# Moving three turns among the steps of an attention pair

## The edit

The old output's turn moves from step 1 to step 2, that of the early maxima from step 3 to step 5, and that of the new output from step 5 to step 8. In the last pair the new output's turn stays in step 5. By `quarter(n, 2)` the four places in the ring come before units 6, 9, 14 and 21 of the round before the change and before units 6, 12, 21 and 32 after it. The calls `maxima(0, 0, TURNPLACES[2], ...)` and `turn_maxima(0, 0)` ahead of the pairs follow: pair 0's early turn comes after unit 20 instead of unit 13. Which of the banks 5, 6, 7 a unit or turn uses follows from the places too.

```diff
-LATETURN, OLDOUT, EARLYTURN, NEWOUT = 0, 1, 3, CLOSES[0] + 2
+LATETURN, OLDOUT, EARLYTURN, NEWOUT = 0, 2, 5, 8
...
                     if n == EARLYTURN and not last:
                         turn_maxima(pair + 1, 0)
-                    if n == NEWOUT:
+                    if n == (CLOSES[0] + 2 if last else NEWOUT):
                         turn_out(pair, 0)
```

## The program it belongs to

```python
c_kv = x @ W_kv_down
k_rope = _rotary_apply(c_kv @ W_k_rope, cos, sin)
k = (c_kv @ W_k_up).reshape(Bb, Tt, NH, HD)
v = (c_kv @ W_v_up).reshape(Bb, Tt, NH, HD)
q = (x @ W_q).reshape(Bb, Tt, NH, HD)
q_rope = _rotary_apply(x @ W_q_rope, cos, sin)
scores = jnp.einsum('bqhd,bkhd->bhqk', q, k)
scores = scores + jnp.einsum('bqr,bkr->bqk', q_rope, k_rope)[:, None]
scores = jnp.where(causal[None, None], -jnp.inf, scores / scale)
w = jax.nn.softmax(scores, axis=-1)
attn = jnp.einsum('bhqk,bkhd->bqhd', w, v).reshape(Bb, Tt, D_MODEL)
```

## Where the time went without the edit

| what | before |
|---|---|
| time, median of 3 runs | 555.93 us (555.92 to 560.0) |
| profiled execution | 558.29 us, span 556.6 us |
| PE busy | 516.7 us, 93% |
| DVE busy | 419.8 us, 75% |
| ACT busy | 256.1 us, 46% |
| PE's share of the chain that ended last | 76% |
| PE idle ahead of L1638 | 3.5 us, of which 2.2 until DMA Qst<-qn_d |

### Profiler output for the unedited kernel

The page is one execution under the profiler, slowest core; times in us unless marked ns, Lnnn a source line. Parts: engine busy times, 40 slices in busy tenths (PEclk is TensorE's granted clock), DMA queues, the critical chain, the costliest instruction groups (busy, mean ns, idle before and its releaser), DMA issues.

```text
span 556.6 us, 11051 instructions
## 1 busy us (share of the span) xinstructions
PE 516.7 (93%) x3522; PEld 330.3 (59%) x3522; DVE 419.8 (75%) x1425; ACT 256.1 (46%) x429; POOL 97.6 (18%) x215
## 2 busy tenths in 40 slices
PE   5979999987899899999999999999999786999995
PEld 2856777863356455555555555655545553676774
DVE  4885989874789687777778777778713968898874
ACT  1844222244533456665665556566577621222222
POOL 2210000011593113031221303121223110000000
PEclk8989999997999899999999999999999969999999
DMA  8895200000044001010100001010000340000002
GB/s 187 171 268 163 48 1 3 1 2 2 0 153 181 29 24 36 5 52 4 39 22 28 30 13 46 2 47 14 0 2 1 118 138 2 1 2 2 1 3 75
DMA packets 25094, 26.70 MB, mean 48 GB/s; under 512 B 6704, under 2 KB 18576, under 8 KB 25040
## 3 DMA queue, kind: packets, MB, share of 16 engines
q1 hardware_dynamic: 24176, 25.63, 16.1%
q10 hardware_dynamic: 864, 0.36, 0.2%
HBM read 17.04 MB, written 8.78 MB: 46 GB/s over the span
## 4 chain that ended last, share of the span: by engine, by line
PE 76%; DVE 9%; DMA 4%; POOL 3%; SPq 2%; ACT 2%; issue 2%; DVEq 0%; ACTq 0%
PE ps L1638 13%; PE ps L1727 13%; PE ps L1664 12%; PE ps L1343 10%; PE ps L1429 7%; PE ps L1444 5%; PE ps L1460 3%; DVE xn L850 2%; PE ps L1634 2%; PE ps L1334 2%; PE ps L1693 2%; DMA x<-in_L_attn_x 1%; PE ps L1257 1%; DMA kn_d<-nl 1%; DVE stats L826 1%
## 5 line engine op out<-in xcount | busy, mean ns | idle before, releaser
L760 ACT ACTIVATE probs<-ps 128x1024 f32<-128x1024 f32 (+3 forms) x192 | 145.9, 811 | 97.1 <-PE ps L1664 96.9
L1178 DVE TENSOR_REDUCE mxh<-ps 128x1 f32<-128x512 f32 (+2 forms) x176 | 114.8, 686 | 28.7 <-PE ps L1638 28.1
L1638 PE MATMUL ps<-Kst,Qst 120*128 120x512 f32 (+3 forms) x384 | 129.2, 402 | 3.5 <-DMA Qst<-qn_d 2.2
L1664 PE MATMUL ps<-Qst,Kst 121*128 121x512 f32 (+3 forms) x384 | 94.4, 352 | 1.2 <-ACT probs L760 0.7
L1638 PEld LDWEIGHTS ps<-Kst,Qst 120*128 120x128 f32 x384 | 66.2, 191 | 45.8 <-DVE mxh L1178 17.2
L514 POOL TENSOR_SCALAR_AFFINE_SELECT probs<-probs 128x256 f32<-128x256 f32 x128 | 51.4, 406 | 200.0 <-ACT probs L760 198.7
L1175 DVE CUSTOM_DVE_ANT_0 summed<-ps,maskf 128x384 f32<-128x384 f32 (+1 forms) x128 | 74.3, 618 | 13.5 <-PE ps L1638 13.5
L1727 PE MATMUL ps<-probs,Vst 128*32 128x512 f32 (+3 forms) x768 | 81.8, 499 | 0.1
L1664 PEld LDWEIGHTS ps<-Qst,Kst 121*128 121x128 f32 x384 | 67.0, 190 | 15.5 <-ACT probs L760 5.7
L1343 PE MATMUL ps<-onehot,xp 128*128 128x512 bf16 (+1 forms) x264 | 68.8, 385 | 7.7 <-DVE onehot L929 6.9
L929 DVE TENSOR_SCALAR onehot<-iotab,posm 128x128 bf16<-128x128 bf16 (+1 forms) x352 | 60.4, 250 | 0.2
(11 more groups left out here) (180 smaller groups left out, 614.9 us busy)
## 6 DMA issues: line engine op xcount, KB each, us to landing
wgn<-in_L_ffn_gate_up_proj SPq DMA_DIRECT2D x8, 384.0 KB, 5.2
guT_d<-gus SPq DMA_DIRECT2D x6, 384.0 KB, 2.7
gus<-guT_d SPq DMA_DIRECT2D x6, 384.0 KB, 5.9
Kst<-kn_d SPq DMA_DIRECT2D x28, 64.0 KB
Qst<-qn_d SPq DMA_DIRECT2D x28, 64.0 KB
wdn<-in_L_ffn_down_proj SPq DMA_DIRECT2D x8, 192.0 KB, 6.2
dnT_d<-dns SPq DMA_DIRECT2D x6, 192.0 KB, 3.6
dns<-dnT_d SPq DMA_DIRECT2D x6, 192.0 KB, 7.7
```

What stands on the lines that cost most here:

```text
L760: e.activation(probs[n % RING][:, 2 * b:2 * b + 2, lo:BANK], ps[:, 2 * b:2 * b + 2, lo:BANK], ACT.Exp, scale=SCALE).then_inc(probs_ready, 1)
L1178: e.tensor_reduce(to, s.rearrange("p (q k) -> p q k", k=w), AX.X, ALU.max).then_inc(mx_ready, 1)
L1638: ins = e.matmul(ps[:, bank, i * w:(i + 1) * w], Qst[p][h][0:ROWS, column(b, jt * P):column(b, jt * P) + P], Kst[p][h][0:ROWS, column(b, o ...
L1664: ins = e.matmul(ps[:, 2 * b + h, lo:BANK], Kst[p][h][0:ROWS + 1, column(b, kt * P):column(b, kt * P) + P], Qst[p][h][0:ROWS + 1, column(b ...
```

## On the chip

Run time went up by 1.0%.

The changed kernel takes 562.05 us (median of 15 executions, 558.7 to 566.3), the kernel before 556.25 us (15 executions, 552.84 to 560.0). The ratio is 1.0101 with a 95% interval of 1.0074 to 1.0129, which is 4.1 to 7.2 us on 556.25. A ratio here leaves out executions in a slower state of the chip (3 of the 22 of the kernel before under Experiments) and is not the quotient of two medians, which is 1.0104 for these two. The profiled execution took 562.16 us, with a span of 560.5 us. Executions of either kernel spread over more than 7 us, so the two traces are read against each other by stretches and not by their spans. The trace after is already 1.13 us ahead at the first store of the attention (156.28 against 157.41), before anything that the change moved, and the profiled execution of the kernel before (558.29 us) lies 2.0 us above its median.

The account below looks back on a forecast made before the run. TensorE was taken to bound the kernel inside the head pairs. The sum was 555.9 us, plus 4.7 for late staging ahead of the pairs, plus 0.2 for clock, with zero for the steady pairs: 560.8 us, range 557.3 to 562.6.

Parts of the forecast that it names:

- The slide: Ahead of the pairs, in SyncE's DMA queue: staging of pair 1 and everything behind it starts 4.7 us late.
- two smaller terms: Steady pairs, counted as zero within 1 us, and clock lost to the longer stall, put at 0.2 us.
- the outcome that was given 0.35: Whole kernel: slower by over 1%, chance 0.35.
- The possible 0.3 us: VectorE ahead of the pairs: unit 20's maxima might end 0.3 us before 168.9 without the old turn.
- The rule behind the sum: Ahead of the pairs: TensorE already waits 2.24 us for the last staging load, so the slide lies wholly on the path.
- the steady pairs: Inside the head pairs: gains and losses of cover counted as zero, within 1 us in all.
- the four terms: Inside a pair: outputs cover 0.2 us in steps 2 and 8, while steps 1 and 3 lose the same cover.
- The prediction's way to no slowdown: Pairs: narrow steps keep 0.2 us each, step 5 gains 0.3; 0.7 a pair in seven takes 4.9 back, giving 555.9.
- the clock: TensorE's longer stall ahead of the pairs may also cost some clock, put at 0.2 us.

## Review

### Why the prediction was right, and where its terms were off

The forecast was 560.8 us within 557.3 to 562.6, a slowdown of 4.9 us; the kernel took 562.05 us, 5.8 over the 556.25 of the kernel before. The direction and the main cause hold. The slide was put 0.3 us too high and two smaller terms were mis-sized; by the traces the terms make 1.1 us less than was forecast. The ratio of 1.0101 is just over the 1% line, in the outcome that was given 0.35; its interval reaches to both sides of that line.

**The main cause, as predicted.** The constant that places the early maxima's turn (the transpose of the row maxima) among a pair's steps also places the first of these turns, in the stretch ahead of the pairs, and there it moved from behind unit 13 to behind unit 20. The queue of SyncE works in order. It has to issue the two loads of the turned maxima (the shift loads) before anything else: the staging of pair 1, the second half of the stores, and the staging that reads them. Counted from the queue's first store, the shift loads were issued 4.65 us later and the last staging load 4.23 us later; TensorE's wait for that load grew from 2.24 to 6.42 us, and TensorE went on 4.42 us later. Three runs show that this is the cause. With only that first turn put back in the changed kernel, the time was 0.995 of the kernel before (0.9921 to 0.998). With only that turn moved in the kernel before, it was 1.0087 (1.0044 to 1.013), against 1.0101 for the whole change. With the turn left late but the queue's two shift loads issued behind the staging loads, it was 1.0003 (0.9968 to 1.0038). The slowdown goes with the queue's order and with nothing inside the pairs.

**The slide was put at 4.7 us and came out at 4.2 to 4.4.** The prediction took unit 20's reduction to end near 168.9, perhaps 0.3 earlier without the old turn, left that 0.3 out, and had staging begin at 170.6. In the trace after, VectorE did the six reductions before the copy in 3.70 us from 163.59, which is 164.72 on the clock of the trace before, 0.33 ahead of 165.05. The possible 0.3 us came true, and staging began 4.34 us late. The rule behind the sum held: TensorE was already waiting for the last load, so there was no slack to take up any of the slide.

The second half of the staging can't be moved ahead of its stores, because these loads read what the stores have written. The Trainium skill, in "DMA: Bandwidth & Descriptors", section "Two DMAs through the same engine are not ordered", says that the issuing engine has to wait on the first DMA's semaphore before it issues the dependent one. This kernel does so, and the trace shows what it costs: the last store was issued at 178.77 and the first load of the second half at 182.78, 4.01 us later.

**Mis-sized: the steady pairs.** The prediction counted them as zero within 1 us, on the ground that the outputs cover 0.2 us of exposed start in steps 2 and 8 and that steps 1 and 3 lose as much. The chain of waits bears the four terms out: the piece behind the weighted sums is now 0.66 us where it was 0.46 in step 1, 0.24 for 0.43 in step 2, 0.43 for 0.24 in step 3, and 0.24 for 0.43 in step 8. They cancel. What the prediction left out is a fifth term of 0.16 us: the unit in step 2 ahead of the weighted sums took 0.44 us before and takes 0.28 after. By the ring's places that unit (unit 11, place 13) reused the bank of the old output's turn (place 10), and its weights were loaded at 317.43, right after VectorE's division of that output ended near 317.3:

```profile
316.96 0.36 DVE L1202 TENSOR_TENSOR xn<-ps,ord 128x64 f32<-128x64 f32 x2
...
317.43 0.19 PEld L1638 LDWEIGHTS ps<-Kst,Qst 120*128 120x128 f32 x1
```

With the old output one step later nothing in step 2 waits for the division. That the bank was what held this unit is read from places and times; no run took that one wait away. A pair went from 31.90 to 31.73 us, 0.84 us over five pairs (an estimate of 1.2 over seven), and it took 31.75 in the run with only the first turn put back. From the late turn of pair 1 to the end of the attention the trace after is 1.03 us shorter (213.08 against 214.11). The prediction's way to no slowdown, 0.7 us gained in each pair, needed four times the 0.17 us that a pair gave.

**Mis-sized: the clock.** The prediction gave the longer stall 0.2 us. Ahead of and behind it the granted clock was, after the change and then before it, in windows of each trace (span, busy time of each engine, then the clock):

```profile
188.40:192.00 3.60, 0.32 (x1) 0.29 (x1) 0.00 (x0) 0.00 (x0) 0.00 (x0) 0.59 0.10 38
192.00:196.00 4.00, 4.00 (x15) 2.02 (x14) 1.38 (x2) 0.89 (x1) 0.00 (x0) 0.51 0.00 0
```
```profile
188.40:192.00 3.60, 3.60 (x23) 1.87 (x23) 1.67 (x3) 1.56 (x2) 0.00 (x0) 0.75 0.00 0
192.00:196.00 4.00, 4.00 (x28) 2.04 (x20) 2.76 (x5) 2.98 (x4) 0.00 (x0) 0.80 0.01 2
```

After the change, TensorE went on at 191.68 at half clock, 1.2 GHz of 2.4, and had all of it again from 196. That cost 4.32 us at about half, some 2.1 us of work; before, 3.6 us at 0.75 and 4.0 us at 0.80 cost 1.7. So the term is 0.4 us by the windows, and 0.38 by the turns: from TensorE's going on to the late turn of pair 1 it is 30.24 us after (191.68 to 221.92) and 29.86 before (188.39 to 218.25).

The mean granted clock of the whole span seems to ask for more: it was 0.968 in 15 executions of the changed kernel and 0.968 in 7 with only the first turn moved, against 0.971 in 22 of the kernel before, 0.971 in 10 with the turn put back and 0.972 in 10 with the queue's order changed. A mean of 0.003 over 560 us is about 1.7 us of clock. But most of this falls into TensorE's idle time, where it costs nothing. In the windows above the changed kernel lost some 3.4 us of clock (3.6 us at 0.59 and 4.0 at 0.51) and the kernel before 1.7, a difference of 1.7 us as in the means; 1.3 us of it was lost before 191.68, while TensorE stood waiting. The Trainium skill, in "TensorE: Matmul & The Clock Gate", section "What's actually happening", has the clock set by how busy TensorE has recently been, with 1.2 GHz as its idle state; the half clock behind the 6.42 us wait agrees.

**Together.** From the queue's first store to the end of the attention the traces give 4.42 us of slide, 0.38 of clock and 1.03 back in the pairs: 3.77 us. That is 1.1 us less than the 4.9 forecast, and a little below the 4.1 to 7.2 measured over many executions. The two traces are 5.03 us apart from the first store to the end of the span, and the other 1.26 us lie behind the attention, in a part that the change does not touch (124.24 us before, 125.50 after). The three other kernels that were run took 124.18 to 124.79 us there, so part of such a difference comes and goes by itself. What makes the measured difference larger than 3.77 us, if it is more than such spread, no run settles. The forecast's 4.9 lies nearer to the measured 5.8 than the traced terms do, and that nearness is in part luck.

### What to carry to other kernels

When a constant places work in a steady loop, look for the lead-in that uses it too: there it can be a queue's turn, and an in-order queue holds all that stands behind one late producer. Where an engine already waits for the last transfer of such a queue, a delay at its head comes out at the end: here 4.65 us at the head became 4.42 us where TensorE went on. Such a small load can go behind transfers that don't depend on it, as long as nothing needs it sooner. With the two shift loads behind eight staging loads, and the turn as late as the change puts it, the kernel took 1.0003 of the time before.

### What was not expected of the hardware

Waits of similar length were followed by different clocks, in one trace each. Behind 1.74 us (the first turn put back) the granted clock stayed 1.00 from 180 to 205. Behind 2.59 us (the queue's other order) it was 0.57 between 188 and 192 and then 1.00, and behind 2.24 us (the kernel before) 0.75 and 0.80 over two stretches of about 4 us. In these two it cost 1.7 us of clock while TensorE was busy, nearly as much as the stall itself, and in the first one nothing. Nor did it fall with the stall: before the change TensorE was back at work from 188.39, the clock was still 1.00 between 189 and 190, and 0.59 between 190 and 191. What decides between the cases is open, since no run changed the length of the stall alone, and it may be part of why executions of one kernel spread over 7 us, which is not shown.
